# Self attention in a Perceiver block: queries and keys projected channel by channel, rotary partners exchanged by DMA

## The edit

The columns of the query and key weights (and their biases) are reordered on the host, so that in each head the 32 first partners come before the 32 second ones. Queries and keys are projected with 128 of these channels as weights and two tiles (256 tokens) streaming, so they come out with channels on the partitions, as the scores want them. A piece is 128 query channels and the same 128 key channels of two tiles; there are 32 pieces, 8 for each pair of tiles. ScalarE copies a piece with its bias into one of four slots, four DMAs of 32 partitions swap the partners between partitions into a second tile, VectorE takes bias and cosine from PSUM, and GpSimd (VectorE for three of the first eight pieces) multiplies the swapped piece by sine and adds it. The transposes of rotated queries and keys, their evictions and the rotated bias are gone. Eight pieces come before the first scores, and each of steps 0 to 5 projects four pieces of the next pair. Values are projected as before, from another PSUM bank.

```diff
+PAIR = 2 * P
+STEPS = TT // 2
+SLOTS = 4
+PIECES = STEPS * HP
+XTB, OTB, VB, QB = 5, 2, 3, (6, 7, 0, 1)
+DVE_PIECES = (3, 5, 7)
-PIECE_BANK = (6, 7, 0, 1, 0, 1)
...
+            def swap(n):
+
+                sp.wait_ge(s["tq_ready"], n + 1)
+                if n >= SLOTS:
+                    sp.wait_ge(rot_done[n % SLOTS], n // SLOTS)
+                for i in range(BT):
+                    to, of = i * S, (i ^ 1) * S
+                    sp.dma_start(sw[to:to + S, n % SLOTS], tq[of:of + S, n % SLOTS]).then_inc(sw_in[n % SLOTS], 16)
+
+            for n in range(PIECES):
+                if n == 2 * HP:
+                    for i in range(RING):
+                        load_shared(i // (HS // P), i % (HS // P), i)
+                swap(n)
...
-            def rotate(n, pieces=range(QKC)):
-                for c in pieces:
-                    i = n * QKC + c
-                    pool.wait_ge(s["rope_ready"], i * 2 + 1)
-                    nc.gpsimd.tensor_tensor(rot[:, c], rcos[:, c], rbias[:, c], ALU.add).then_inc(s["rot_half"], 1)
-                    pool.wait_ge(s["rope_ready"], i * 2 + 2)
-                    pool.wait_ge(s["rot_half"], n * QKC // 2 + c + 1 if len(pieces) < QKC else i + 1 - QKC)
-                    nc.gpsimd.tensor_tensor(rot[:, c], rot[:, c], rsin[:, c], ALU.add).then_inc(s["rot_ready"], 1)
+            def rotate(n):
+
+                slot, par = n % SLOTS, n // HP % 2
+                pool.wait_ge(sw_in[slot], 16 * BT * (n // SLOTS + 1))
+                half = sw[:, slot].rearrange("p h (b s) -> p (h b) s", s=S)
+                nc.gpsimd.tensor_tensor(half, half, rope_sin[:].unsqueeze(1).to_broadcast([P, 4 * BT, S]), ALU.mult).then_inc(s["sin_done"], 1)
+                turns[0] += 1
+                pool.wait_ge(s["sin_done"], turns[0])
+                pool.wait_ge(s["rope_ready"], n + 1)
+                nc.gpsimd.tensor_tensor(qkT[par][:, n % HP], qkT[par][:, n % HP], sw[:, slot], ALU.add).then_inc(rot_done[slot], 1)
...
-            def heads_t(t):
-
-                for i in range(4):
-                    act.wait_ge(s["qkT_ps"], t * 4 + i + 1)
-                    nc.scalar.activation(qkT[:, 4 * i:4 * i + 4].rearrange("p j t -> p (j t)"), ps[:, 2 + i], ACT.Copy)\
-                       .then_inc(s["qkT_ready"], 1)
+            def piece(n):
+
+                slot = n % SLOTS
+                act.wait_ge(s["qk_ps"], n + 1)
+                if n >= SLOTS:
+                    act.wait_ge(sw_in[slot], 16 * BT * (n // SLOTS))
+                for h in range(2):
+                    ins = nc.scalar.activation(tq[:, slot, h], ps[:, QB[n % 4], h * PAIR:(h + 1) * PAIR], ACT.Identity,
+                                               bias=bqk[:, h * HP + n % HP:h * HP + n % HP + 1])
+                ins.then_inc(s["tq_ready"], 1)
...
-            def rope(n, c):
-
-                dve.wait_ge(s["qk_ps"], n * QKC + c + 1)
-                heads = CH // DA
-                bank = ps[:, PIECE_BANK[c]].rearrange("p (h d) -> p h d", d=DA)
-                nc.vector.tensor_tensor(rcos[:, c].rearrange("p (h d) -> p h d", d=DA), bank,
-                                        rope_cos[:].unsqueeze(1).to_broadcast([P, heads, DA]), ALU.mult).then_inc(s["rope_ready"], 1)
-                dst = rsin[:, c].rearrange("p (h i e) -> p h i e", h=heads, e=2)
-                src = ps[:, PIECE_BANK[c]].rearrange("p (h i e) -> p h i e", h=heads, e=2)
-                sin = rope_sin[:].rearrange("p (i e) -> p i e", e=2).unsqueeze(1).to_broadcast([P, heads, DA // 2, 2])
-                nc.vector.tensor_tensor(dst, src[:, :, :, ::-1], sin, ALU.mult).then_inc(s["rope_ready"], 1)
+            def rope(n):
+
+                dve.wait_ge(s["tq_ready"], n + 1)
+                cos = rope_cos[:].unsqueeze(1).to_broadcast([P, 2 * BT, S])
+                for h in range(2):
+                    ins = nc.vector.scalar_tensor_tensor(qkT[n // HP % 2][:, n % HP, h].rearrange("p (b s) -> p b s", s=S),
+                                                         ps[:, QB[n % 4], h * PAIR:(h + 1) * PAIR].rearrange("p (b s) -> p b s", s=S),
+                                                         bqk[:, h * HP + n % HP:h * HP + n % HP + 1], cos, ALU.add, ALU.mult)
+                ins.then_inc(s["rope_ready"], 1)
...
+            for n in range(4):
+                rope(n)
+            second_norm(2, TT)
+            rope(4)
+            rope(5)
+            rotate(3)
+            rope(6)
+            rope(7)
+            rotate(5)
             tile_lo(1)
-            norm_stats(2, TT, s["x1_ready"], lambda t: t + 1)
+            rotate(7)
...
-            def heads_t(t, first):
-                pe.wait_ge(s["rot_ready"], t * QKC + QKC)
-                pe.wait_ge(s["xtT_ready"], min(t + 2, TT) if isinstance(t, int) else t + 2)
-                if not first:
+            def project(n):
+
+                turn, j = n // HP, n % HP
+                if n < HP:
+                    pe.wait_ge(s["x1_ready"], min(n + 1, 4))
+                if j == 0:
+                    pe.wait_ge(s["xtT_ready"], turn + 1)
+                if n >= 4:
+                    pe.wait_ge(s["rope_ready"], n - 3)
+                if n >= HP and n % 4 < 2 and n >= HP + 8:
+                    pe.wait_ge(s["ao_ready"], 2 * ((n - HP) // 4 - 1))
+                for h in range(2):
+                    for k in range(KD):
+                        w = (slice(None), k, slice(h * HA * DA + j * P, h * HA * DA + (j + 1) * P))
+                        x = (slice(None), k, slice(turn * PAIR, (turn + 1) * PAIR))
+                        ins = parts(ps[:, QB[n % 4], h * PAIR:(h + 1) * PAIR], (wqkv_hi[w], xT_hi[x]), (wqkv_lo[w], xT_lo[x]), k == 0, k == KD - 1)
+                ins.then_inc(s["qk_ps"], 1)
...
             def head_scores(t):
-                pe.wait_ge(s["qkT_ready"], t * 4 + 4)
+                for done in rot_done:
+                    pe.wait_ge(done, HP // SLOTS * (t // 2 + 1))
+                pe.wait_ge(s["va_ready"], (t + 1) * VC)
+                pe.wait_ge(s["xtT_ready"], min(t // 2 + 2, STEPS))
+                if t >= 2:
+                    pe.wait_ge(s["x2_ready"], t - 1)
+                qk = qkT[t // 2 % 2][:, :, :, t % 2 * P:(t % 2 + 1) * P]
...
+            def tile_step(t):
+                if t < TT - 2:
+                    project(HP + 4 * t)
+                    project(HP + 4 * t + 1)
                 head_scores(t)
...
+                if t > 0:
+                    head_mix(t - 1)
+                if t < TT - 2:
+                    project(HP + 4 * t + 2)
+                    project(HP + 4 * t + 3)
+                if t in (1, 3):
+                    tile_t((t + 3) // 2)
+                if t == TT - 2:
+                    project_values(t + 1)
+                if t > 0:
                     head_out(t - 1)
+                if t < TT - 2:
+                    project_values(t + 1)
...
+            tile_t(0)
+            for n in range(HP):
+                project(n)
+            tile_t(1)
+            project_values(0)
+            for t in range(TT - 2):
+                tile_step(t)
```

More of the change, by code:

```diff
@@ L29 @@
 CH = 512
-QKC = 2 * HA * DA // CH
 VC = HA * DA // CH
@@ L147, in perceiver @@
         x2 = ExitStack()
[L148 to L154, removed]
+        qkT = [sb(f"qkT{i}", [P, HP, 2, PAIR], stack=x2) for i in range(2)]
+        sw = sb("sw", [P, SLOTS, 2, PAIR], stack=x2)
         va = [sb(f"va{i}", [P, HA * DA], stack=x2) for i in range(2)]
@@ L184, in perceiver @@
         lgT = yT[:, 0, 0:HT]
-        sb("behind_x2", [P, 4552], stack=x3)
-        hid = [sb(f"hid{i}", [P, T], stack=x3) for i in range(2)]
+        hid = [tq[:].rearrange("p n h t -> p (n h t)")[:, i * T:(i + 1) * T] for i in range(2)]
         x3.close()
@@ L232, in perceiver @@
         c_in = [s["c_in0"], s["c_in1"]]
+        sw_in = [s[f"sw_in{i}"] for i in range(SLOTS)]
+        rot_done = [s[f"rot_done{i}"] for i in range(SLOTS)]
         ffn_in = [s[f"w_in{i}"] for i in range(RING)]
@@ L335, in load_weights @@
                 sp.dma_start(cwb[par][HE:P], cw_dram[bass.ds(i * 2 + 1, 1)].to_broadcast([HE, T])).then_inc(cwb_in[par], 16)
-            for n in range(NS):
-                if n >= RING:
-                    sp.wait_ge(s["w2_ready"], n - RING + 1)
+            def swap(n):
[10 more added lines that the diff above has]
+                swap(n)
+            for n in range(RING, NS):
+                sp.wait_ge(s["w2_ready"], n - RING + 1)
                 load_shared(n // (HS // P), n % (HS // P), n % RING)
@@ L454, in _ @@
                     step(j, r)
[L456 to L476, removed]
             for j in (5, 6, 7):
@@ L526, in split @@
                 halves(w2_raw[par][:], w2_hi[par][:], w2_lo[par][:], n * 2 + 2, ones[:]).then_inc(s["w2_ready"], 1)
-            pool.wait_ge(s["rb_step"], 2 * QKC * CH // WC)
-            rotate(0, range(QKC // 2))
+            pool.wait_ge(s["rope_in"], 48)
+            for n in range(HP):
```

(233 more changed lines are left out.)

82 lines of the change are left out of this document (36 added, 46 removed).

## What the kernel has to compute

```python
def _rope(q, k, seq_len, head_dim):
    half = head_dim // 2
    pos = jnp.arange(seq_len, dtype=jnp.float32)[:, None]
    freq = 1.0 / 10000.0 ** (jnp.arange(half, dtype=jnp.float32) / half)
    angles = pos * freq[None, :]
    sin = jnp.sin(angles)[None, None]
    cos = jnp.cos(angles)[None, None]
    def rot(t):
        t = t.reshape(*t.shape[:-1], half, 2)
        t0, t1 = (t[..., 0], t[..., 1])
        r0 = t0 * cos - t1 * sin
        r1 = t1 * cos + t0 * sin
        return jnp.stack([r0, r1], axis=-1).reshape(*t0.shape[:-1], head_dim)
    return (rot(q), rot(k))
...
qkv = x @ qkv_w + qkv_b          # 256 -> 3 x 16 x 64
q, k, v = (qkv[0], qkv[1], qkv[2])
q, k = _rope(q, k, S, D)
attn = jnp.einsum('bhqd,bhkd->bhqk', q, k) / scale
attn = jax.nn.softmax(attn, axis=-1)
out = jnp.einsum('bhqk,bhkd->bhqd', attn, v)
return out.reshape(B, S, H * D) @ out_w + out_b
```

## The kernel as it stood

| what | value |
|---|---|
| median of three runs | 631.24 us (631.11 to 631.31) |
| the profiled execution | 631.77 us, its span 630.0 us |
| granted TensorE clock, mean | 0.994 |
| TensorE matmul busy | 601.2 us (95%) |
| VectorE busy | 493.9 us (78%) |
| ScalarE busy | 340.9 us (54%) |
| GpSimd busy | 417.7 us (66%) |
| self-attention stage | about 233 to 385 us of the span |
| issue to landing, 128 KB of the qkv weights (median) | 2.4 us |

### Its profile

How to read it: one execution, slowest core, us unless ns; L and a number is a source line. 1 busy time by engine, 2 the same in 40 slices (tenths; PEclk the granted TensorE clock), 3 DMA queues, 4 the chain that set the end, 5 groups by cost and what they waited for, 6 DMA issues and landing times.

```text
span 630.0 us, 12819 instructions
## 1 busy us (share of the span) xinstructions
PE 601.2 (95%) x4080; PEld 502.7 (80%) x4080; DVE 493.9 (78%) x846; ACT 340.9 (54%) x802; POOL 417.7 (66%) x428
## 2 busy tenths in 40 slices
PE   5999999999999988899999999899999999999997
PEld 5788888888888886788888787688888888888884
DVE  6599999999999879977777978574777777777763
ACT  4687777777777612443433356664444444444440
POOL 4577675767999945467765691186777777777930
PEclk9999999999999999899999999999999999999998
DMA  7211212121212003000000001018865556555301
GB/s 240 109 52 50 75 50 75 50 75 53 72 54 71 1 1 84 2 2 1 1 0 0 18 17 35 0 52 188 179 150 140 135 136 139 150 150 137 97 1 67
DMA packets 37592, 45.76 MB, mean 73 GB/s; under 512 B 6592, under 2 KB 28608, under 8 KB 37440
## 3 DMA queue, kind: packets, MB, share of 16 engines
q1 hardware_dynamic: 37568, 45.46, 27.0%
HBM read 44.14 MB, written 1.31 MB: 72 GB/s over the span
## 4 chain that ended last, share of the span: by engine, by line
PE 84%; DVE 10%; ACT 4%; issue 2%; DMA 1%; DVEq 0%
PE ps L1237 21%; PE ps L1238 20%; PE ps L1239 20%; PE ps L1302 5%; PE ps L1290 5%; PE ps L1317 5%; ACT sc L692 2%; PE ps L1426 2%; PE ps L1436 2%; DVE rsin L985 1%; DVE rcos L980 1%; DVE oT_lo L1021 1%; DVE pTd L1015 1%; DVE rot L992 1%; DVE smax L996 1%
## 5 line engine op out<-in xcount | busy, mean ns | idle before, releaser
L511 POOL TENSOR_TENSOR w_hi<-w_raw,ones 128x256 fp32r<-128x256 f32 x80 | 74.5, 931 | 66.8 <-PE ps L1239 66.8
L1111 DVE TENSOR_TENSOR wqkv_lo<-hid,wqkv_hi 128x512 fp32r<-128x512 f32 x80 | 72.9, 948 | 56.2 <-ACT wqkv_hi L771 56.1
L513 POOL TENSOR_TENSOR w_lo<-w_raw,w_hi 128x256 fp32r<-128x256 f32 x80 | 84.4, 1055 | 6.3
L771 ACT ACTIVATE wqkv_hi<-hid 128x512 fp32r<-128x512 f32 x80 | 46.6, 625 | 76.7 <-PE ps L1239 76.3
L412 POOL TENSOR_TENSOR probs<-probs,rsum 128x512 f32<-128x512 f32 x32 | 49.2, 1537 | 36.4 <-DVE rsum L892 36.4
L1179 DVE TENSOR_TENSOR hid<-hid,cwb 128x512 f32<-128x512 f32 x64 | 71.9, 1161 | 0.8 <-ACT hid L762 0.6
L499 POOL TENSOR_TENSOR rot<-rcos,rbias 128x512 f32<-128x512 f32 x28 | 36.0, 1286 | 54.7 <-DVE rcos L980 54.7
L762 ACT ACTIVATE hid<-ps,hbias 128x512 f32<-128x512 f32 x72 | 49.7, 690 | 33.6 <-PE ps L1239 33.2
L876 DVE SCALAR_TENSOR_TENSOR cT_lo<-c_raw,nclT,cT_hi 128x256 fp32r<-128x256 f32 x64 | 66.6, 1079 | 1.1 <-ACT cT_hi L589 1.1
L1237 PE MATMUL ps<-wqkv_hi,w_hi 128*128 128x512 f32 x160 | 63.9, 399 | 0.0
L1239 PE MATMUL ps<-wqkv_hi,w_lo 128*128 128x512 f32 x160 | 63.9, 399 | 0.0
(11 more groups left out here) (201 smaller groups left out, 1687.4 us busy)
## 6 DMA issues: line engine op xcount, KB each, us to landing
cwb<-cw_scratch SPq DMA_DIRECT2D x64, 256.0 KB, 3.9
c_raw<-in_keys_t SPq DMA_DIRECT2D x32, 256.0 KB, 2.7
w_raw<-in_L_ffn_w SPq DMA_DIRECT2D x64, 128.0 KB, 3.5
wraw<-in_L_attn_qkv_w SPq DMA_DIRECT2D x24, 128.0 KB, 2.4
w_raw<-in_L_ffn_sw SPq DMA_DIRECT2D x16, 128.0 KB, 2.6
resid<-in_x SPq DMA_DIRECT2D x2, 512.0 KB, 4.4
w_raw<-in_qk_bias SPq DMA_DIRECT2D x1, 1024.0 KB, 4.7
wraw<-in_L_attn_out_w SPq DMA_DIRECT2D x8, 128.0 KB, 2.6
```

What stands on the lines that cost most here:

```text
L511: nc.gpsimd.tensor_tensor(hi, raw, one, ALU.mult).then_inc(s["ffn_hi_ready"], 1)
L513: return nc.gpsimd.tensor_tensor(lo, raw, f32(hi), ALU.subtract)
L1111: nc.vector.tensor_tensor(h_lo[par][:, cols], hid[par][:, cols], f32(h_hi[par][:, cols]), ALU.subtract)\
```

## On the chip

Run time stayed within half a per cent, down by 0.36%.

The kernel after the change takes 628.74 us (median of 11 runs, 626.49 to 630.83), the kernel before 631.17 us (11 runs, 629.94 to 631.31). The ratio is 0.9964, 95% interval 0.9951 to 0.9978: 2.4 us faster. The profiled execution took 628.41 us with a span of 626.4 us, against 631.77 and 630.0 before, so the two profiled executions differ by 3.4 us.

What follows compares the result with a forecast made beforehand. TensorE was taken to bound self-attention: eight steps giving back about 1.4 us each, 11 us, less 2 us for exchange latency in four pairs and 1 us in the last steps, make 8 us, so 631.2 becomes 623 us, range 616 to 632.

Steps and rivals of the forecast that it cites:

- TensorE bounds the stage, and the transposes are worth 1.75 us a step: Self-attention: TensorE, busy 17.58 of 18.00 us in a middle step, sets the time; dropping 16 transposes frees 1.75 us a step.
- Half the columns at half the price, 0.12 us; net gain 1.4 us a step: Query and key projections: 48 matmuls of 256 columns replace 24 of 512, 5.6 becoming 5.8 to 6.0 us; net 1.4 us a step.
- At the start TensorE idles 4.1 us, and about the same is expected: Before the first scores: eight pieces must be turned, yet TensorE's 4.1 us of idling stays about the same.
- VectorE drops its sine products and was not the limit: Self-attention steps: VectorE, busy 13.52 of 18.00 us, loses its sine products and does not limit the time.
- A piece's exchange takes 2.4 us, and each of four pairs loses 0.5 us: Before each pair's scores: last two pieces' chain, with a 2.4 us DMA, takes 8.5 of about 9 us; 2 us allowed overall.
- The last steps lose 1 us: End of self-attention: no projection is left to fill waits, costing 1 us more.
- The strongest way to the other side: Four slots tie exchanges to earlier turns, adding 3 us a pair and 4 at the start: about 636 us; slower given 0.13.

## Looking back

### Why the time fell by 2.4 us and not by 8

**The main cause.** Removing the transposes of queries and keys freed about 14 us of TensorE, and more than half of it, 8.2 us, went into waits, most of them at two places where two other chains, of nearly the same length, took over: VectorE's queue, and the exchange of partners by DMA with GpSimd's turning behind it. The places are the start, where eight pieces must be turned before the first scores, and the step into tile 6. Put back into the changed kernel, the 16 transposes a tile made it 643.67 us, 14.9 us slower than its 628.74, a part of that by a lower clock. With the exchange left out the kernel took 628.16 us; with VectorE relieved (three turns at the start shrunk to one column, the residual add taken ahead of the transposes of the probabilities, another order at the start) and the exchange kept, 627.45 us; with both, 621.95 us. (The other order alone made it 627.05 us, the other order with the exchange left out 626.23.) Either chain relieved by itself gave at most 2.5 us, both 6.8 us, of which about 1.8 us (an estimate from 0.992 against 0.989 in the median runs) are the higher clock.

**The account**, from the two traces. The transposes had cost 14.0 us (1.75 us for each of eight tiles). Of these, 8.2 went into waits of TensorE (23.5 us in the stage after, 15.3 before). About 1.5 went into a low clock (4.8 us lost against 3.3 in the whole execution, as busy time times the missing share of the granted clock). About 1.0 went into the projections (384 matmuls at 0.12 us against 192 at 0.235). That leaves 3.3 us; the two profiled executions differ by 3.4 us, and the medians by 2.4.

Point by point, as the prediction put it:

- *TensorE bounds the stage, and the transposes are worth 1.75 us a step.* The price was right: 14.9 us for eight tiles when they were put back, with some low clock in it. That TensorE bounds the stage held for the steps in the middle alone, where it was busy for 17.7 to 18.0 of 18 us, and there by a margin of 0.3 us over VectorE's loop.
- *Half the columns at half the price, 0.12 us; net gain 1.4 us a step.* The price was right. The gain of a full step was larger, 2.1 us (18.00 to 15.85 us between scores); the wait of 0.4 to 0.6 us before each output projection, which went too, is about the difference.
- *At the start TensorE idles 4.1 us, and about the same is expected.* **This step failed.** The allowance was taken over from the kernel before, where one tile had to be ready for the first scores; now two tiles have to be. Until the scores of tile 2 TensorE waited 10.5 us (1.50, 4.01, 2.58, 1.36 and 1.06) against 6.6 (0.93, 0.61, 2.49, 2.07 and 0.52): 3.9 us more where none was allowed for, and the low clock took 3.3 us there against 1.6. The first scores came 27.9 us after the first projection, instead of 19.7. The two longest waits were for VectorE, which worked on pieces, took the norm of the next tiles and worked on pieces again before it wrote the low half of those tiles:

```profile
250.09 0.66 PE L1382 MATMUL ps<-ident,xn 128*128 128x128 f32 x4 [4.01 <-DVE xn L951]
...
257.67 0.45 PE L1219 MATMUL ps<-xT_hi,wqkv_hi 128*128 128x256 f32 x1 [2.58 <-DVE xT_lo L957]
...
262.24 2.06 PE L1427 MATMUL ps<-qkT 64*128 64x128 f32 x32
```

- *VectorE drops its sine products and was not the limit.* **This failed too.** Its busy share was read, and not its place in the loop. The scores of a tile wait for the residual add of two tiles earlier (both use PSUM bank 2), and that add came last in VectorE's step. In the kernel before, TensorE waited for the same add ahead of the third group of a tile's projections, and the slack was 2.4 us (the add ended at 318.32 us, those matmuls began at 320.74); a gain of 2.1 us a step all but uses that up. VectorE in the step before tile 6, after:

```profile
344.09 1.29 DVE L1007 TENSOR_TENSOR oT_lo<-ps,oT_hi 128x512 fp32r<-128x512 f32 x2 [3.55 <-ACT oT_hi L693]
345.29 0.68 DVE L982 TENSOR_REDUCE smax<-sc 128x16 f32<-128x512 f32 x1
...
347.49 1.65 DVE L965 SCALAR_TENSOR_TENSOR qkT<-ps,bcol,rope_cos 128x256 f32<-128x256 f32 x4
...
351.22 2.85 DVE L1001 STREAM_TRANSPOSE pTd<-ex 32x512 f32<-32x512 f32 x4
354.11 0.42 DVE L1015 TENSOR_TENSOR resid<-ps,resid 128x256 f32<-128x256 f32 x1
```

  From the scores of tile 5 at 338.95 us this loop runs to 354.53, 15.6 us, about the 15.85 us of a whole step. So the two pieces less that TensorE projects in the step into tile 6 could not shorten it, and without the exchange the wait there stayed at 3.2 us, ended by that add.
- *A piece's exchange takes 2.4 us, and each of four pairs loses 0.5 us.* The term was mis-sized: before the scores of tiles 2, 4 and 6 TensorE waited 1.06, 0.32 and 3.61 us (the first is counted at the start above). The first piece projected for the step into tile 6 was copied by 338.2 us, its four DMAs were issued one behind the other, and GpSimd got it at 343.10: 4.9 us. GpSimd's eight operations then ended at 354.88, 0.35 us behind VectorE's add, hence the name on the 3.61 us wait:

```profile
343.10 1.30 POOL L481 TENSOR_TENSOR sw<-sw,rope_sin 128x512 f32<-128x512 f32 x1 [3.19 <-DMA sw<-tq]
...
353.62 1.26 POOL L485 TENSOR_TENSOR qkT<-qkT,sw 128x512 f32<-128x512 f32 x1
```

- *The last steps lose 1 us.* After the scores of tile 6 the waits were 1.8 us longer than before, and the clock fell to 0.57 from 394 to 398 us, 1.5 us more; the kernel before lost as much from 619 to 623 us, where the kernel after lost nothing. The clock stood nowhere in the sum.
- *The strongest way to the other side* had GpSimd's backlog and the exchange make it 636 us; they do hold the kernel where VectorE lets them, but they did not make it slower.

Not separated: what the earlier residual add and the shrunk turns each gave within their 4.3 us, and, in the second chain, the exchange from GpSimd's two operations a piece behind it, whose work was never taken out. Whether fewer DMAs a piece or a second issuing queue would free the kernel with the exchange complete was not tried.

### What to carry to other kernels

When work is taken off the engine that bounds a stage, write down for each of its waits the whole loop that feeds it, other engines' places in their queues and shared PSUM banks included: the gain ends where the second longest loop lies, here within 0.3 us of the step itself. If leaving out the engine that the profile names as releaser brings nothing, another chain may end at almost the same time, and only a run that relieves both shows the price of either. A change that widens the unit of work (here from one tile to two) makes the start of the pipeline longer, and that start has to be sized anew.

### What the runs showed of the hardware

Here the DMAs were dear by their number. On the SP queue one took 0.59 us (median) to issue and another 2.0 us to land, 64 KB each. At the start they stood nearly back to back: the 32 DMAs of the first eight pieces took the queue 21.1 us from 237.45 us on, and VectorE got the last swapped piece at 260.03, 2.2 us before the first scores:

```profile
237.45 26.97 SPq L335 DMA_DIRECT2D sw<-tq  x37
```

The Trainium skill, page "DMA: Bandwidth & Descriptors", section "Anatomy of one DMA", puts the fixed cost of a DMA issued by GpSimd at about 2.0 us, most of it the receipt of the last write; the 2.0 us from issue to landing here, from SP and between places in SBUF, are of the same size.

VectorE's small operations were stretched while GpSimd worked. An operation on 128x6 elements in the norm at the start took seven times what the same operation took in the kernel before, where GpSimd was idle beside it (first line after, second before):

```profile
247.05 1.19 DVE L845 SCALAR_TENSOR_TENSOR nwt<-nwt,vare 128x6 f32<-128x6 f32 x1
```

```profile
248.91 0.17 DVE L858 SCALAR_TENSOR_TENSOR nwt<-nwt,vare 128x6 f32<-128x6 f32 x1
```

The Trainium skill, page "SBUF — State Buffer", section "Who interferes with whom", has it that a VectorE instruction with two SBUF inputs contends with a GpSimd instruction that reads SBUF, and that the lock on the ports they share is exclusive. The trace agrees: the 1.19 us end at 248.24, with the GpSimd operation that ran from 246.95 to 248.21. An operation with one input was stretched as well, 1.02 us against 0.17 on the same 128x6 elements. In VectorE's loop before tile 6 the subtraction of the maximum and the product after it took 1.56 and 1.14 us, where both took 0.69 us in the kernel with the transposes put back. Such stretches also lie in the 6.4 us (242.03 to 248.44) that the norm took at the start.

The changed kernel's runs spread over 4.3 us (626.49 to 630.83) where those of the kernel before spread over 1.4: their mean granted clock ranged from 0.986 to 0.994, and the fastest run had the highest.
